# Attention with three rotating banks for the transposed scores and a bank of its own for the small products

## The chip, the cores and the metric

The kernel runs on one core of a Trainium2 chip. What counts is the device time of one execution in microseconds (us). The core has a matrix engine (TensorE, PE in the profile, with its weight loads as PEld), VectorE (DVE), ScalarE (ACT), GpSimd (POOL) and SyncE (SP, here only a queue of transfers). Each runs its own list of instructions in the order in which it was written and waits on semaphores. PSUM, into which TensorE writes, has eight banks of 512 float32 columns.

## What is computed

The block takes 16 images of 64 channels, 56 x 56. An attention over windows comes first, then a long-convolution mixer with a residual. Only the attention concerns the change:

```python
# 49 windows of 8 x 8 pixels per image; the 4 best windows of each by mean q.k
qkv = xw @ qkv_w + qkv_b                       # after a normalisation over channels
r_idx = top_k(q_win @ k_win.T, 4)
k_sel, v_sel = kv_pix[r_idx]                   # 256 keys for the 64 pixels of a window
attn = softmax(einsum('npqhd,npkhd->nphqk', qh * SCALE, kh))   # 8 heads of 8
out = einsum('nphqk,npkhd->npqhd', attn, vh) + lepe            # lepe: 3 x 3 convolution of v
x2 = x + out @ wo_w + wo_b                     # then a second normalisation, for the mixer
```

## The kernel before

Two images form a duo; there are 8. Each image has 7 rows of 7 windows, so a duo has 14 *units* of 7 windows each: `u` counts units in a duo, `g` over all, `w` the window in the unit, `n` windows over all (784). `slot(d, u, ...)` of each engine lists one unit's work; the order across engines comes from semaphores alone, through `hold` (a wait and a count).

Per window TensorE makes the scores twice. `scores(n, half)` puts queries on partitions and keys on columns, two head pairs of 256 keys into bank `half` (0 or 1); VectorE's `row_max` takes the maximum from it. That runs 11 windows ahead (`LEAD`). The maxima of one unit are split in three on GpSimd (`split_max`), transposed on TensorE in window 4 (`TURN`, `transpose_max`), copied by VectorE (`copy_max`) and laid by a transfer as extra rows into the queries, so that `scores_t` yields keys on partitions, maximum already subtracted: 8 products into two of the four banks 2 to 5, two windows in turn. ScalarE takes one exponential of 1024 columns from both banks (line 778) and `weighted` multiplies it with the gathered values into bank 6 (`OB`). Sums of the exponentials travel by transfers through DRAM, are inverted (`invert`), come back spread over partitions (`Rb`), and `normalise` multiplies.

Beside this each duo's units prepare the next duo: in units 0 to 6 (`fresh`) `mean`, `centre`, `variance`, `log_var` and `scale` for a tile; in units 1 to 7 (`behind`) queries, keys and values of the tile before, and `values_t`, the values with pixels on partitions, in two parts that `keep_vt` copies; SyncE stores them all. In units 7 to 13 (`conv`) VectorE makes the 3 x 3 convolution in nine `tap` instructions, placed by `TAPS_AT`, from image rows `VH` that a transfer loads, and `project_conv` and `add_conv` finish it. In unit 8 the best windows are chosen (`window_sums`, `window_qk`, `logits`, `top_windows`). `project` (line 1157) and `add` (line 963) handle the unit before last; `mean2` and `variance2` the second normalisation, in a few units. Units of the last duo have no next duo to prepare.

Half of the small products go into bank 7 (`misc`). The others (`mean`, `variance`, both `values_t`, `project`) and the transposed maxima go into score bank `n % 2`: the first score product of a window is put into the other bank, and the second waits until the small product's reader is done (`turned`). So the order of the halves is 1,0 for even and 0,1 for odd windows.

The lines that the prediction steps through: 1184 (`scores`), 937 (`row_max`), 1202 (`scores_t`), 778 (exponential), 1221 (`weighted`), 1157, 963, 926 and 923 (`tap`), 932 (`add_conv`), 1129 (`values_t`), 1118 (keys), 897 (`window_qk`), 954 (`normalise`), 1144 (`logits`), 1104 (`mean`). The mixer after the attention is not touched.

## Time and profile before

| | |
|---|---|
| time, median of 3 runs | 3727.08 us (3723.25 to 3728.59) |
| the profiled execution | 3719.64 us, of which the span from first to last instruction is 3717.8 |
| busy in the span | PE 2779.8 us (75%), PEld 1800.6 (48%), DVE 2238.8 (60%), ACT 1800.6 (48%), POOL 1539.1 (41%) |
| mean granted TensorE clock | 0.935 of full speed |
| attention loop | first exponential at 335.3 us, last at 2897.1 |

Busy time counts instructions on the engine; waiting, register work and the issue of transfers are not in it. TensorE's ends are modelled, and its products overlap their weight loads, so starts are more trustworthy than ends.

### The profile page before, as it was taken

Reading aid. Unit: us, or ns where it says so; the run is one execution under the profiler, and the core shown is the slowest. Engines: PE = TensorE matmul, PEld = TensorE weight load, DVE = VectorE, ACT = ScalarE, POOL = GpSimd, SP = SyncE. Lnnn points to the kernel's source line nnn. Section 1 sums busy time; section 2 is a strip of 40 time slices with the busy share of each in tenths; the row PEclk is TensorE's granted clock in tenths of the full one; section 3 lists DMA queues with packets and bytes.
Section 4 is the critical chain, followed back from the end, with each engine's and each line's share of the span. In section 5 each row is a group of like instructions: output and inputs, shape, how many; then the busy total and the mean of one; then the engine's idle time right before and its main releaser. Section 6 shows DMA issues by size and latency. Waiting matters only on the chain. (4 is left out here: it accounts for less than half of the span.)

```text
span 3717.8 us, 143329 instructions
## 1 busy us (share of the span) xinstructions
PE 2779.8 (75%) x47952; PEld 1800.6 (48%) x47952; DVE 2238.8 (60%) x3629; ACT 1800.6 (48%) x3516; POOL 1539.1 (41%) x5280
## 2 busy tenths in 40 slices
PE   4505877887787788778778877877777367999955
PEld 1202544554454455445445544544445126777745
DVE  3235678667767866876686677668665253344422
ACT  2202755675575567557556755765555222333300
POOL 1012556556655655665565566556654000000000
PEclk9999999998999999999899999999999677899977
DMA  2341554454465446445544644554421586799889
GB/s 73 102 97 47 158 132 107 123 153 113 101 156 132 105 121 157 115 98 153 130 104 115 158 111 109 147 139 103 93 54 37 78 246 151 154 190 182 175 216 289
DMA packets 828723, 485.57 MB, mean 131 GB/s; under 512 B 570951, under 2 KB 807880, under 8 KB 822888
## 3 DMA queue, kind: packets, MB, share of 16 engines
q1 hardware_dynamic: 765392, 410.37, 45.5%
q10 hardware_dynamic: 62720, 67.46, 7.2%
q8 instruction: 335, 5.49, 0.6%
q14 instruction: 276, 2.26, 0.2%
HBM read 264.44 MB, written 209.19 MB: 127 GB/s over the span
## 5 line engine op out<-in xcount | busy, mean ns | idle before, releaser
L937 DVE TENSOR_REDUCE Mx<-ps 128x2 f32<-128x512 f32 x1568 | 1079.2, 689 | 482.0 <-PE ps L1184 461.3
L778 ACT ACTIVATE Pr<-ps 128x1024 f32<-128x1024 f32 x784 | 802.1, 1023 | 876.4 <-PE ps L1202 859.4
L539 POOL COPY Ksel<-Kexp 96x128 int32 x3136 | 897.2, 324 | 595.1 <-PE ps L1202 466.4
L1184 PE MATMUL ps<-Ksel,Qbd 96*128 96x256 bf16 x3136 | 620.4, 281 | 294.5 <-DVE Mx L937 243.1
L1221 PE MATMUL ps<-Pr,Vsel 128*9 128x64 f32 x25088 | 517.2, 223 | 77.3 <-issue 29.6
L1184 PEld LDWEIGHTS ps<-Ksel,Qbd 96*128 96x128 bf16 x3136 | 221.1, 98 | 704.0 <-issue 666.9
L1221 PEld LDWEIGHTS ps<-Pr,Vsel 128*9 128x9 f32 x25088 | 386.5, 92 | 274.9 <-issue 272.3
L1202 PE MATMUL ps<-Qbd,Ksel 99*128 99x128 bf16 x6272 | 494.1, 223 | 5.1 <-DMA Qbd<-MT 3.3
L1202 PEld LDWEIGHTS ps<-Qbd,Ksel 99*128 99x128 bf16 x6272 | 427.9, 99 | 58.1 <-issue 35.7
L552 POOL COPY Vsel<-Vpx 64x72 f32 x1568 | 432.8, 303 | 43.7 <-issue 38.1
L926 DVE SCALAR_TENSOR_TENSOR XT<-VH,taps,XT 128x448 f32<-128x448 f32 x448 | 338.6, 756 | 8.2
L701 ACT ACTIVATE Vsel<-Vpx 64x72 f32 x1568 | 321.8, 251 | 42.1 <-DMA Vpx<-v_dram 21.9
L1157 PE MATMUL ps<-O,woh 128*64 128x448 f32 x448 | 206.5, 586 | 25.0 <-DVE O L954 24.9
L559 POOL CAST Mb<-Mx 128x28 bf16<-128x28 f32 x112 | 28.6, 255 | 458.4 <-DVE Mx L937 458.4
L1150 PE MATMUL ps<-XT,wo 128*128 128x448 f32 x112 | 67.9, 694 | 140.5 <-DVE XT L926 140.3
L1883 PE MATMUL mps<-Vh,Mbd 35*64 35x128 f32 x4096 | 147.1, 302 | 16.3 <-issue 9.2
L709 ACT ACTIVATE O<-ps 128x512 f32<-128x512 f32 x224 | 121.6, 543 | 68.2 <-PE ps L1221 65.3
L963 DVE TENSOR_TENSOR XP<-XP,ps 64x448 f32<-64x448 f32 x112 | 69.3, 619 | 135.1 <-PE ps L1157 115.4
L1883 PEld LDWEIGHTS mps<-Vh,Mbd 35*64 35x64 f32 x4096 | 134.5, 152 | 27.0 <-issue 27.0
L1768 DVE COPY Gs<-mps 128x512 f32<-128x512 f32 x128 | 88.6, 692 | 75.5 <-PE mps L1883 75.5
L2008 PE MATMUL mps<-E,Y 128*128 128x98 f32 x512 | 79.2, 332 | 70.3 <-DMA Y<-y_dram 70.3
L1901 PE MATMUL mps<-Fw,Sin 128*64 128x128 f32 x1024 | 122.8, 284 | 10.4 <-DVE Gs L1768 9.4
(168 smaller groups left out, 3320.8 us busy)
## 6 DMA issues: line engine op xcount, KB each, us to landing
q_dram<-Pq SPq DMA_DIRECT2D x336, 112.0 KB
k_dram<-Pk SPq DMA_DIRECT2D x336, 112.0 KB, 2.2
Kexp<-k_dram ACTq DMA_DIRECT2D x112, 336.0 KB, 4.2
Qbd<-q_dram SPq DMA_DIRECT2D x224, 168.0 KB, 3.6
Vpx<-v_dram ACTq DMA_DIRECT2D x224, 126.0 KB, 3.3
s_dram<-S SPq DMA_DIRECT2D x8, 2048.0 KB, 13.6
Sin<-s_dram SPq DMA_DIRECT2D x64, 256.0 KB
z_dram<-Zs SPq DMA_DIRECT2D x128, 128.0 KB, 2.3
```

The costliest lines, as they stand in the source:

```text
L539: nc.gpsimd.tensor_copy(dst[:, w, :, k, :], src[:, :, bass.ds(win[k] * (PX // 2), PX // 2)])\
L552: nc.gpsimd.tensor_copy(Vsel[par][half, w, k // 2], Vpx[b][half, bass.ds(win[k], 1)])\
L701: nc.scalar.activation(Vsel[par][half, w, k // 2], Vpx[b][half, bass.ds(win[k], 1)], ACT.Copy).then_inc(v_gathered, 1)
L778: nc.scalar.activation(Pr[k][:].rearrange("q c p h x -> q (c p h x)"), ps[:, ST0 + 2 * k:ST0 + 2 * k + 2, :].rearrange("q a b -> q (a b)") ...
L926: nc.vector.scalar_tensor_tensor(out=out, in0=src, scalar=taps[:, k:k + 1], in1=out, op0=ALU.mult, op1=ALU.add).then_inc(tap_done, 1)
L937: nc.vector.tensor_reduce(Mx[u % 2][:, 2 * half:2 * half + 2, w], ps[:, half, :].rearrange("q (p k) -> q p k", p=2), AX.X, ALU.max).then_i ...
L1157: last_mm = mm(side[bank][C * m:C * m + C, :], woh[:, a, :], O[par][:, :, a, :], start=(a == 0), stop=(a == 1))
L1184: last = mm(ps[:, half, (p % 2) * KEYS:(p % 2) * KEYS + KEYS], query(g, w, p, QROWS), Ksel[g % 2][0:QROWS, w, p, :, :].rearrange("r k x -> ...
L1202: last = mm(ps[:, ST0 + 2 * k + c, p * 128:p * 128 + 128], Ksel[u % 2][0:SROWS, w, p, 2 * c:2 * c + 2, :].rearrange("r k x -> r (k x)"), q ...
L1221: last = mm(ps[32 * j:32 * j + HD + 1, OB, col + 64 * a:col + 64 * a + 64], Vsel[u % 2][:, w, c, h, :], Pr[k][:, c, h // 2, h % 2, :], sta ...
L1883: last = mm(ps[C * h:C * h + C, (2 * n + r) % 4, 128 * e:128 * e + 128], Mbd[rows, n, e, :], Vh[rows, :, h, :], start=True, stop=True)
L1901: mm(ps[0:C, bank, col:col + 128], Sin[:, k, b * C:b * C + C], Fw[:, k, 0:2 * NB], start=True, stop=True)
```

## The change

The transposed scores get three banks (2 to 4) instead of four, and each half (512 columns) is produced, handed over and exponentiated by itself. Bank 5 takes the small products that stood in the score banks; a chain `empty2` of "who used it last" orders them. The score banks 0 and 1 are filled in the order 0,1 in every window but the one with the transposed maxima, which always use bank 0. Small products, and their readers on VectorE and ScalarE, move to other places of the window. The core of the diff:

```diff
+TURNED = (TURN + LEAD) % NWIN
-TAPS_AT = [(0, 1), (0, 1), (0, 1), (1, 1), (0, 1), (1, 1), (1, 0)]
+TAPS_AT = [(0, 0), (1, 1), (0, 1), (1, 1), (0, 1), (1, 1), (1, 0)]
-        ST0, OB, MISC = 2, 6, 7
+        ST0, ST_BANKS, SIDE_BANK, OB, MISC = 2, 3, 5, 6, 7
-        side = [ps[:, b, 0:ROW] for b in range(2)]
+        side = ps[:, SIDE_BANK, 0:ROW]
+        def halves(aw):
+            return (1, 0) if aw == TURNED else (0, 1)
...
 ScalarE, slot:
+                    if w == 3 and behind:
+                        keep_vt(lag, 0, SIDE_BANK)
+                    if w == 4 and behind:
+                        keep_v(lag)
+                    if w == 5 and behind:
+                        keep_vt(lag, 1, SIDE_BANK)
...
-                    hold(act, "act", st_ready, g * NWIN + w + 1)
                     hold(act, "act", pv_done, g * NWIN + w - 1)
-                    nc.scalar.activation(Pr[k][:].rearrange("q c p h x -> q (c p h x)"),
-                                         ps[:, ST0 + 2 * k:ST0 + 2 * k + 2, :].rearrange("q a b -> q (a b)"),
-                                         ACT.Exp, scale=SCALE).then_inc(exp_done, 1)
-                    if w == 1 and behind:
-                        keep_vt(lag, 0, (g * NWIN + w + LEAD) % 2)
-                        second_q(lag)
-                    if w == 5 and behind:
-                        keep_vt(lag, 1, (g * NWIN + w + LEAD) % 2)
-                        second_k(e, u - 1)
+                    for c in range(2):
+                        step = (g * NWIN + w) * 2 + c
+                        hold(act, "act", st_ready, step + 1)
+                        nc.scalar.activation(Pr[k][:, c].rearrange("q p h x -> q (p h x)"),
+                                             ps[:, ST0 + step % ST_BANKS, :],
+                                             ACT.Exp, scale=SCALE).then_inc(exp_done, 1)
...
-                    if w == 4 and behind:
-                        keep_v(lag)
-                    if w == 3 and fresh:
-                        log_var(t, side[(g * NWIN + w + LEAD) % 2])
+                    if w == 4 and fresh:
+                        log_var(t, side)
...
 VectorE, slot:
-                    if w == 0 and fresh:
-                        centre(t, side[n % 2])
-                    if w == 2 and g >= 2:
-                        add(d if u > 1 else d - 1, (u - 2) % UNITS, g - 2, n % 2)
+                    if w == 0 and behind:
+                        rest_q(lag)
+                    if w == 3 and behind:
+                        rest_k(e, u - 1)
...
                     if more:
-                        row_max(n, au, aw, 1 - n % 2)
-                    if w == 0 and behind:
-                        rest_q(lag)
-                    if w == 1 and g >= 2:
-                        normalise(g - 2, u % 2)
+                        row_max(n, au, aw, halves(aw)[0])
+                    if w == 0 and fresh:
+                        centre(t, side)
                     if w == 1 and before is not None:
                         scale2(before[0] * NWIN + before[1])
-                    if w == 2 and behind:
-                        rest_k(e, u - 1)
+                    if w == 2 and g >= 2:
+                        add(d if u > 1 else d - 1, (u - 2) % UNITS, g - 2)
...
                     if more:
-                        row_max(n, au, aw, n % 2)
+                        row_max(n, au, aw, halves(aw)[1])
+                    if w == 0 and g >= 2:
+                        normalise(g - 2, u % 2)
...
 TensorE:
             def scores_t(g, u, w):
-                hold(pe, "pe", exp_done, g * NWIN + w - 1)
                 for c in range(2):
+                    step = (g * NWIN + w) * 2 + c
+                    hold(pe, "pe", exp_done, step - ST_BANKS + 1)
                     for p in range(HP):
-                        last = mm(ps[:, ST0 + 2 * k + c, p * 128:p * 128 + 128],
+                        last = mm(ps[:, ST0 + step % ST_BANKS, p * 128:p * 128 + 128],
...
-                last.then_inc(st_ready, 1)
+                    last.then_inc(st_ready, 1)
...
                     scores_t(g, u, w)
-                    if w == 0 and fresh:
-                        mean(t, side[bank], max_done, place(held, bank))
-                    if w == 1 and behind:
-                        values_t(lag, 0, bank, max_done, place(held, bank))
-                    if w == 2 and g >= 2:
-                        project(g - 2, (u - 2) % UNITS, bank, max_done, place(held, bank))
-                    if w == 3 and fresh:
-                        variance(t, side[bank], max_done, place(held, bank))
...
-                    if w == 5 and behind:
-                        values_t(lag, 1, bank, max_done, place(held, bank))
...
+                    if w == 2 and g >= 2:
+                        project(g - 2, (u - 2) % UNITS, *empty2)
+                        empty2 = (proj_added, g - 1)
                     if more:
-                        scores(n, 1 - bank)
+                        scores(n, halves(aw)[0])
                     if w > 0:
                         weighted(g, u, w - 1)
...
+                    if w == 0 and fresh:
+                        mean(t, side, *empty2)
+                        empty2 = (cen_ready, t + 1)
...
                     if more:
-                        if turned is not None:
-                            hold(pe, "pe", *turned)
-                        scores(n, bank)
+                        if w == TURN:
+                            hold(pe, "pe", mt_copied, g + 2)
+                        scores(n, halves(aw)[1])
+                    if w == 2 and behind:
+                        values_t(lag, 0, SIDE_BANK, *empty2)
+                        empty2 = (vt_sb, lag * 2 + 1)
+                    if w == 3 and fresh:
+                        variance(t, side, *empty2)
+                        empty2 = (std_ready, t + 1)
+                    if w == 4 and behind:
+                        values_t(lag, 1, SIDE_BANK, *empty2)
+                        empty2 = (vt_sb, lag * 2 + 2)
...
```

`mean2` moves behind the second score half as well. Waits of SyncE and GpSimd on `st_ready` count in halves.

## Rows read from the trace of the kernel before

**Rows 1.** Busy time by stretch: bounds, length, busy (instructions) PE, PEld, DVE, ACT, POOL; clock; DMA.
```profile
1363.30:1475.10 111.80, 98.95 (x1683) 61.99 (x1681) 76.18 (x127) 81.16 (x162) 62.61 (x235) 1.00 0.60 153
...
1498.10:1526.60 28.50, 18.54 (x332) 11.33 (x335) 18.12 (x38) 11.06 (x24) 13.27 (x46) 0.88 0.42 103
1526.60:1637.10 110.50, 84.50 (x1593) 51.68 (x1586) 96.30 (x150) 61.03 (x126) 75.47 (x235) 0.98 0.44 105
2668.70:2763.10 94.40, 71.38 (x1565) 46.82 (x1565) 58.15 (x91) 55.66 (x116) 52.80 (x230) 1.00 0.31 66
```

**Rows 2.** Waits, whole span: who waited for whom, us in total, times, longest.
```profile
PE ps L1184 <- DVE Mx L937: 243.1, 439, 1.5
```

**Rows 3.** Timeline, last duo: start, us, engine, line, operation [idle before, releaser].
```profile
2705.18 0.39 PE L1184 MATMUL ps<-Ksel,Qbd 96*128 96x256 bf16 x2
...
2705.72 0.69 DVE L937 TENSOR_REDUCE Mx<-ps 128x2 f32<-128x512 f32 x1 [0.43 <-PE ps L1184]
...
2706.57 0.38 PE L1184 MATMUL ps<-Ksel,Qbd 96*128 96x256 bf16 x2 [0.54 <-DVE Mx L937]
...
2707.02 0.63 PE L1221 MATMUL ps<-Pr,Vsel 128*9 128x64 f32 x32
...
2707.59 0.39 PE L1184 MATMUL ps<-Ksel,Qbd 96*128 96x256 bf16 x2
```

**Rows 4.** Groups by shape, ScalarE, units 2 to 6: busy, mean ns | idle before.
```profile
L778 ACT ACTIVATE Pr<-ps 128x1024 f32<-128x1024 f32 x36 | 36.8, 1023 | 18.9 <-PE ps L1202 17.3 <-issue 1.3
...
L709 ACT ACTIVATE O<-ps 128x512 f32<-128x512 f32 x5 | 3.0, 597 | 0.1
```

**Rows 5.** Timeline, unit 2: transfers that ScalarE's queue issues.
```profile
1382.05 1.23 ACTq L721 DMA_DIRECT2D Vpx<-v_dram  x2
```

**Rows 6.** Timeline, unit 3, TensorE's order in windows 1 and 2.
```profile
1387.35 1.09 PE L1129 MATMUL ps<-wv,Xn 128*64 128x128 f32 x8
...
1389.45 1.02 PE L1118 MATMUL ps<-Xn,wk 128*128 128x448 f32 x2
...
1390.31 0.38 PE L1184 MATMUL ps<-Ksel,Qbd 96*128 96x256 bf16 x2
...
1390.53 0.61 PE L1202 MATMUL ps<-Qbd,Ksel 99*128 99x128 bf16 x8
...
1391.07 1.72 PE L1157 MATMUL ps<-O,woh 128*64 128x448 f32 x4
...
1392.72 0.39 PE L1184 MATMUL ps<-Ksel,Qbd 96*128 96x256 bf16 x2
...
1393.04 0.64 PE L1221 MATMUL ps<-Pr,Vsel 128*9 128x64 f32 x32
1393.05 0.61 DVE L963 TENSOR_TENSOR XP<-XP,ps 64x448 f32<-64x448 f32 x1 [1.51 <-PE ps L1157]
```

**Rows 7.** Groups by shape, VectorE, units 9 to 13.
```profile
L926 DVE SCALAR_TENSOR_TENSOR XT<-VH,taps,XT 128x448 f32<-128x448 f32 x40 | 33.4, 835 | 0.0
...
L932 DVE SCALAR_TENSOR_TENSOR XC<-ps,wob,XC 128x448 f32<-128x448 f32 x6 | 4.1, 684 | 4.8 <-PE ps L1150 4.8
```

**Rows 8.** Timeline, unit 8, the wait for the image rows.
```profile
1505.69 0.45 DVE L923 TENSOR_SCALAR XT<-VH,taps 128x448 f32<-128x448 f32 x1 [5.33 <-DMA VH<-vimg_dram]
1506.06 0.26 DVE L897 TENSOR_SCALAR qw<-ps,bq 128x49 f32<-128x49 f32 x1
...
1506.65 0.37 PE L1144 MATMUL ps<-kw,qw 64*49 64x49 f32 x2 [4.90 <-DVE kw L898]
...
1507.01 1.08 DVE L954 TENSOR_TENSOR O<-O,Rb 128x896 f32<-128x896 f32 x1
...
1508.86 3.25 PE L1157 MATMUL ps<-O,woh 128*64 128x448 f32 x4
```

**Rows 9.** Timeline, unit 0, the mean's input.
```profile
1313.98 1.67 PE L1104 MATMUL ps<-XT,ones 128*128 128x448 f32 x2 [2.67 <-DMA XT<-in_x]
```

**Rows 10.** One line's instructions: ns min/median/max, first and last start.
```profile
L926 DVE SCALAR_TENSOR_TENSOR XT<-VH,taps,XT x448: 576/678/1850, 214.6 to 2625.1; 128x448 f32<-128x448 f32 x150
```

More of the change, by code:

```diff
@@ L268, in place @@
         def place(n, half):
-            return n * 2 + (half == n % 2) + 1
+            return n * 2 + (half ^ (n % NWIN == TURNED)) + 1
+        def halves(aw):
+            return (1, 0) if aw == TURNED else (0, 1)
         def late(d, u, first):
@@ L954, in normalise, with add @@
                 nc.vector.tensor_tensor(flat, flat, Rb[:, :], ALU.mult).then_inc(on_ready, 1)
-            def add(d, u, g, bank):
+            def add(d, u, g):
                 m, i = u // NWIN, u % NWIN
@@ L962, in add @@
                 part = XP[rows, i * ROW:i * ROW + ROW].rearrange("c (y w x) -> c w y x", y=WS, w=NWIN)
[L963 removed]
+                nc.vector.tensor_tensor(part, part, side[rows, :].rearrange("c (w y x) -> c w y x", y=WS, w=NWIN),
                                         ALU.add).then_inc(proj_added, 1)
@@ L1000, in _ @@
             for n in range(LEAD):
-                for half in (1 - n % 2, n % 2):
+                for half in halves(n % NWIN):
                     row_max(n, n // NWIN, n % NWIN, half)
-            copy_max(0, LEAD % 2)
+            copy_max(0)
             def slot(d, u, first, last):
@@ L1076, in _ @@
             normalise(g - 1, 0)
-            add(duos - 1, UNITS - 2, g - 1, 0)
+            add(duos - 1, UNITS - 2, g - 1)
             invert(g)
@@ L1081, in _ @@
             normalise(g, 1)
-            add(duos - 1, UNITS - 1, g, 1)
+            add(duos - 1, UNITS - 1, g)
             centre2(tiles - 1, LAST)
@@ L1150, in project_conv, with project @@
                 mm(misc, wo[:, :], Lp[:, :], start=True, stop=True).then_inc(conv_ready, 1)
-            def project(g, u, bank, s, value):
+            def project(g, u, s, value):
                 m, par = u // NWIN, u % 2
@@ L1176, in scores @@
                 g, w = n // NWIN, n % NWIN
-                if half != n % 2:
+                if half == halves(w)[0]:
                     hold(pe, "pe", k_gathered, n * TOPK + TOPK)
@@ L1247, in _ @@
             for n in range(LEAD):
-                for half in (1 - n % 2, n % 2):
+                for half in halves(n % NWIN):
                     scores(n, half)
-            transpose_max(0, LEAD - 1, LEAD % 2)
+            transpose_max(0, LEAD - 1)
             def slot(d, u, first, last):
@@ L1306, in slot @@
                         weighted(g - 1, (u - 1) % UNITS, LAST)
+                    if w == 0 and fresh:
+                        mean(t, side, *empty2)
+                        empty2 = (cen_ready, t + 1)
+                    if w == 1 and behind:
+                        keys(lag, *empty)
+                        empty = (k_res, lag + 1)
                     if w == 0 and u == NWIN + 1 and not last:
@@ L1311, in slot @@
                         logits(e)
-                    if w == 1 and behind:
-                        keys(lag, *empty)
-                        empty = (k_res, lag + 1)
                     if w == 3 and behind:
```

63 lines of the change are left out of this document (32 added, 31 removed).

## The prediction

> **What bounds the kernel now.** I read the span first, then busy time by stretch, then what ended TensorE's idle time, and last the timeline of one loop turn. One turn of the attention loop (a unit: 7 windows, 112 of them) is cut where its first exponential starts. The stretches of duo 3 and of the last duo [rows 1] give, per unit: units 2 to 6, 111.8/5 = 22.36 us; unit 8, 28.5; units 9 to 13, 110.5/5 = 22.1; units 2 to 6 of the last duo, which have no next duo to prepare, 94.4/5 = 18.88. No engine fills these. In units 2 to 6 TensorE is busy 98.95 of 111.8 and VectorE 76.18; in units 9 to 13 VectorE leads with 96.30 of 110.5; in the last duo nobody passes 71.38 of 94.4. So the loop is held by handshakes on top of two nearly full engines. The largest that ends TensorE's idle time is the row maximum: 243.1 us in 439 waits before the score products of line 1184 [rows 2].
>
> The last duo's timeline shows why [rows 3]. The halves of the scores go to banks 0 and 1 in the order 1,0 then 0,1, so the second half of one window and the first half of the next use the same bank. The product starts at 2705.18, its maximum at 2705.72 (0.54 later), and the same bank's next product only at 2706.57, 0.16 after the maximum ends: 1.39 us from product to product, of which TensorE idles 0.54 although it has the transposed scores to do in between. The zigzag exists because one of the two banks lends itself in each window to a small product (mean, projection and so on), whose reader must finish before the second half can be written.
>
> **The change part by part.**
>
> *Bank order.* With the small products gone from banks 0 and 1, both halves go 0,1,0,1, and a product waits for a maximum a whole window old. Only the window with the transposed maxima keeps the order 1,0, so 2 of 7 round trips stay. They stand behind the variance product in window 3 and the second value product in window 4 in units that have them, and are bare in the last duo.
>
> *Three banks, half exponentials.* The exponential of 1024 columns takes 1.023 us; a 512-column copy on the same engine 0.597 [rows 4]. No row has a 512-column exponential: between 0.51 (half of 1.023) and 0.60. I take 0.60, as the copy has the same shape and source, so 7 x (2 x 0.597 - 1.023) = 1.2 us more ScalarE time per unit. In units 2 to 6 ScalarE is busy 81.16/5 = 16.2, issues up to 1.23 us of transfers [rows 5] and, as an estimate, half of that once more, so 19.2 after the change against 22.4: covered, by 3 us. If the cover is gone, it is a rival below. In return the first half starts about 0.3 us earlier. The second half's product now waits for the first exponential of the window before, a window sooner than with four banks; queued behind it on TensorE are both score products and the weighted sum.
>
> *Small products in bank 5.* The same instructions, later in the window, each waiting for the previous user of one bank. I lay out unit 3's successor with start-to-start times of unit 3 [rows 6]: a score half 0.22 to 0.32, transposed scores 0.54 (1390.53 to 1391.07), projection 1.65, a 448-column product 0.86 (1389.45 to 1390.31), and from the last duo the weighted sum 0.57 (2707.02 to 2707.59); the value product is 1.09 for four windows. TensorE's work is then 7 x 1.65 = 11.6 for the windows, 5 x 0.86 for mean, variance, keys, values and queries, 1.65, about 1.9 for the two value products and 0.2 for the transpose: 19.6 us. Waits that stay, in order of time: the maximum of window 0 behind the normalisation chain, about 0.1; the first value product for the `add` that frees bank 5 (projection, score half, maximum 0.69, add 0.61): 0.8; the second for the logarithm behind two exponentials and the values copy: 0.65; the queries for `scale` behind the last maximum: 0.3. Sum 21.5, taken as 21.6: **0.76 us** less per unit than 22.36. Bounds: 0 (the new waits eat all) to 1.8 (they vanish).
>
> Behind the `add` wait stand the next window's transposed scores; behind the logarithm likewise. ScalarE's copies of the value products and of the values move ahead of the exponential: what queues behind them is that exponential, and SyncE's store of the value tile, with the stores of the image values, queries, keys and the image load of unit 8 queued behind it on SP. GpSimd's gathers wait for the same transposed scores as before, counted in halves; they lose nothing.
>
> *Units 9 to 13* are VectorE's: 96.30/5 = 19.26 busy. Its wait for the convolution's projection stays, 4.8/6 = 0.8 [rows 7]; leftovers I put at 0.85 (variance chain, small gaps). That makes 20.9, so **1.2** less than 22.1 (0.5 to 1.8). The taps lose no instruction, only their places: 9 before, 9 after.
>
> *Units 7 and 8.* In unit 8 VectorE stands 5.33 us before the first tap for the image rows, and TensorE 4.90 for the `kw` that VectorE has queued behind that tap; the projection then runs at the lower of the two clocks, 3.25 against 1.72 [rows 6, 8]. The tap moves one window back: normalisation 1.08, two small adds of 0.26 and a maximum 0.69 get ahead of it, 2.3 us of the wait filled. `kw` is no longer behind it, so the logits go on; I give 2.0 for VectorE's later wait for that slow projection, and 0.7 in unit 7 as in units 2 to 6. **5.0** together (2 to 6.5).
>
> *Units 0 and 1.* The mean waits 2.67 us for its input at the very front of the window [rows 9]. Now a score half (0.32) and the weighted sum (0.57) go first: **0.9**. Unit 1 gains 0.3, as its second variance chain starts later.
>
> *Last duo.* Windows of 1.65, the projection 1.65, transpose 0.2, bare round trips of 0.6 twice: 14.6; the split of the maxima on GpSimd ahead of the transpose adds about 0.6. So 15.2 against 18.88, 3.7 less; over 14 units, some with late products, I take **3.2** (1.8 to 3.9).
>
> Sum: 7 duos x (5 x 0.76 + 5 x 1.2 + 5.0 + 1.2) = 7 x 16.0 = 112, and 14 x 3.2 = 45: 157 us. The profiled execution has a span of 3717.8 and took 3719.64 in all; the median of the runs is 3727.08, 0.2% above it. 3719.6 - 157 = 3563, on the median's scale 3570.
>
> **A rule against this change.** Taps average 835 ns in units 9 to 13 [rows 7], while the shortest tap of the kernel takes 576 [rows 10]: 0.26 us each, 2.1 per unit, is spent beside GpSimd's gathers. The Trainium skill (SBUF — State Buffer, section Who interferes with whom) says that a VectorE instruction with two SBUF inputs and a GpSimd instruction that reads SBUF hold the shared read port one at a time. The taps read VH and XT, the gathers read SBUF, and the spread from 576 to 1850 ns agrees. What denser orders would cost by that is the third rival.
>
> **The rivals.**
>
> 1. *Slower: ScalarE in the ring.* In units 1 to 7 three copies (0.69, 0.59, 0.48 estimated from the copy rows) now stand ahead of an exponential and wait for TensorE, and with three banks TensorE waits for that exponential half a window sooner. If every one is exposed with its half exponential: 1.76 + 3 x 0.6 = 3.6 us per unit, 49 units, 176 us, against 123 us from the other stretches. 3719.6 + 53, so 3780. It decides from 2.5 us exposed per unit. Against it: 3 us of slack on ScalarE in these units, and exponentials that mostly wait for TensorE. Chance 0.08.
> 2. *New waits replace old ones.* The add and logarithm waits take all of units 1 to 7, units 9 to 13 gain half, units 7 and 8 only 2.0: 7 x (0.9 + 3.0 + 2.0) + 45 = 86, so 3640. For it: TensorE is 98.95 of 111.8 already. Chance 0.17.
> 3. *The port.* The taps' excess doubles when VectorE leaves fewer gaps: 35 x 2.1 = 74 us back, 3645. For it: units 9 to 13 have the gathers at their densest. Against: GpSimd waits too in these units (75.47 busy of 110.5). Chance 0.09.
> 4. *The round trip isn't the last duo's limit.* If ScalarE or GpSimd holds it at 18.9, the 45 us don't come: 3615. Against: the idle gap of 0.54 stands in each window. Chance 0.08.
>
> **How the numbers follow.** Forecast 3570, its own range 3520 to 3620, chance 0.52; still faster, 0.06. Rivals as above. The range 3500 to 3660 takes in the forecast, rivals 2 to 4 up to their far ends and leaves out rival 1 and the tails, some 0.15. About 0.2% (7 us) can be told from no change. Slower by more: rival 1, 0.08. Within: the far ends of rivals 2 and 3, 0.05. Faster: 0.87.
>
> **What the profile would show.** Right: waits of line 1184's products for the row maximum under 100 us in total; units of 15 to 16 us in the last duo, 21.6 in units 2 to 6, 21 in 9 to 13, 24 to 25 in unit 8; half exponentials near 0.60. Wrong: transposed scores waiting for exponentials (rival 1), value products idle for over 1.5 us per unit on the add or the logarithm (rival 2), taps near 1.1 us (rival 3), or a last duo still near 19 (rival 4).

## The result, and the profile after

The changed kernel takes 3584.51 us (median of 4 runs, 3562.07 to 3595.58) against 3725.16 us (3721.75 to 3728.59) for the kernel before beside it: a ratio of 0.9615, 95% interval 0.9564 to 0.9665. A repeat of 6 runs gave 3571.74 against 3721.82, ratio 0.9581 (0.9553 to 0.9609). The prediction of 3570 us, range 3500 to 3660, holds. Its terms don't all hold, and they are taken one by one below.

The profiled execution took 3562.07 us. The top of its page: span, then busy time, share and instructions of each engine.

```profile
span 3560.2 us, 145374 instructions
PE 2720.7 (76%) x47952; PEld 1775.1 (50%) x47952; DVE 2234.4 (63%) x3629; ACT 1835.6 (52%) x4300; POOL 1565.2 (44%) x5280
```

Apart from the exponential (784 more ScalarE instructions) the counts are those of before, and no engine passes 76%: most of the time came out of waiting. Of the 157.6 us that the span lost, TensorE's idle time gave 98.5. Its busy time gave the other 59.1, for the same 47952 products at the same mean granted clock (0.935 before, 0.934 after). Its ends are modelled, and how much of a handover the profile counts as busy time wasn't settled. The groups of instructions of the whole span (busy, mean ns of one | idle before, releaser) name the wait; the first two lines are the row maximum and its product, the third the half exponential.

```profile
L946 DVE TENSOR_REDUCE Mx<-ps 128x2 f32<-128x512 f32 x1568 | 1070.0, 686 | 423.4 <-PE ps L1193 416.8
...
L1193 PE MATMUL ps<-Ksel,Qbd 96*128 96x256 bf16 x3136 | 629.0, 283 | 76.8 <-DVE Mx L946 65.9
...
L791 ACT ACTIVATE Pr<-ps 128x512 f32<-128x512 f32 x1568 | 850.4, 594 | 526.2 <-PE ps L1211 507.2
```

The score products' wait for the maximum, 243.1 us in [rows 2], is 65.9 now. Busy time by stretch answers to [rows 1]: units 2 to 6, unit 8, units 9 to 13 of duo 3, and units 2 to 6 of the last duo (bounds, length, busy PE, PEld, DVE, ACT, POOL, clock, DMA).

```profile
1308.33:1417.02 108.69, 95.68 (x1653) 60.71 (x1653) 77.28 (x126) 81.86 (x196) 65.21 (x234) 1.00 0.61 155
1442.06:1469.07 27.01, 21.63 (x325) 13.38 (x323) 18.26 (x38) 11.52 (x31) 14.71 (x46) 0.72 0.46 120
1469.07:1574.40 105.33, 84.29 (x1600) 52.25 (x1598) 92.66 (x150) 63.47 (x161) 75.21 (x235) 0.98 0.45 108
2550.60:2630.84 80.24, 67.96 (x1564) 46.06 (x1557) 56.09 (x92) 57.14 (x150) 55.54 (x225) 1.00 0.37 78
```

The last duo's five units fell from 94.4 to 80.24 us. TensorE's busy time in them fell from 71.38 to 67.96, so of the 14.2 us gained 10.7 were idle time. Units 2 to 6 fell from 111.8 to 108.69 only, and TensorE idles for 13.0 of it, as long as before (12.9). What fell there is its busy time, 98.95 to 95.68: new waits took the place of the old ones in full, which the experiments come back to.

The last duo's timeline, in the stretch that answers to [rows 3] (start, us, engine, line, operation, [idle before, releaser]):

```profile
2571.92 0.39 PE L1193 MATMUL ps<-Ksel,Qbd 96*128 96x256 bf16 x2
...
2572.46 0.69 DVE L946 TENSOR_REDUCE Mx<-ps 128x2 f32<-128x512 f32 x1 [1.73 <-PE ps L1193]
...
2572.81 0.39 PE L1193 MATMUL ps<-Ksel,Qbd 96*128 96x256 bf16 x2
...
2573.04 0.61 PE L1211 MATMUL ps<-Qbd,Ksel 99*128 99x128 bf16 x8
...
2573.49 0.38 PE L1193 MATMUL ps<-Ksel,Qbd 96*128 96x256 bf16 x2
2573.56 1.08 ACT L791 ACTIVATE Pr<-ps 128x512 f32<-128x512 f32 x2 [1.70 <-PE ps L1211]
```

The product at 2571.92 fills bank 0, its maximum runs at 2572.46, and bank 0's next product starts at 2573.49 without an idle time before it. In between stands the product of the other bank, at 2572.81, where TensorE stood idle for 0.54 us before the change. Two half exponentials in a row last 1.08 us together.

To place the gain I cut each kernel's timeline where the first exponential of a unit starts and averaged the units over duos 0 to 6 (last duo: units 2 to 6, and all 14). All figures are us per unit; loop is from the first to the last exponential.

| kernel | loop | u0 | u1 | u2-6 | u7 | u8 | u9-13 | last u2-6 | last all |
|---|---|---|---|---|---|---|---|---|---|
| before | 2561.7 | 25.76 | 25.19 | 22.44 | 23.94 | 29.54 | 22.16 | 18.87 | 19.25 |
| change | 2421.0 | 23.67 | 23.58 | 21.79 | 23.24 | 26.48 | 21.10 | 16.05 | 17.22 |
| change, repeated | 2428.5 | 24.11 | 23.63 | 21.73 | 23.19 | 26.49 | 21.15 | 17.06 | 17.57 |
| old order | 2597.6 | 27.81 | 25.74 | 23.93 | 23.64 | 26.08 | 21.95 | 19.10 | 19.22 |
| half exponentials alone | 2562.0 | 25.87 | 24.63 | 22.20 | 23.15 | 29.96 | 22.56 | 19.17 | 19.29 |
| old places | 2443.3 | 24.20 | 23.35 | 21.03 | 23.60 | 30.16 | 21.68 | 15.99 | 17.07 |
| old places, new taps | 2391.3 | 23.96 | 23.48 | 20.97 | 24.70 | 25.40 | 21.01 | 16.36 | 17.10 |
| old tap place | 2466.1 | 24.98 | 23.60 | 21.86 | 22.92 | 30.02 | 21.34 | 16.52 | 17.40 |
| short taps | 2412.5 | 25.01 | 23.59 | 21.78 | 22.04 | 26.60 | 20.65 | 17.15 | 17.64 |
| turn in window 5 | 2598.8 | 23.47 | 24.38 | 23.81 | 24.43 | 26.15 | 23.77 | 15.88 | 17.45 |
| copy early | 2417.1 | 23.17 | 23.45 | 21.44 | 23.50 | 26.61 | 21.31 | 16.77 | 17.43 |
| add first | 2418.0 | 24.88 | 22.99 | 21.51 | 22.67 | 26.56 | 21.11 | 16.75 | 17.60 |
| copy early, add first | 2395.8 | 22.61 | 22.72 | 21.25 | 23.29 | 26.77 | 21.10 | 16.63 | 17.55 |
| and rest_k early | 2381.1 | 23.50 | 22.84 | 20.76 | 22.76 | 27.28 | 21.08 | 16.23 | 17.29 |

The loop got 140.7 us shorter in the profiled execution. That the medians differ by as much (3725.16 - 3584.51 = 140.65) is chance: the profiled execution was the fastest of its four, and 157.6 us faster than the profiled one before. What it gained beyond the loop lies mostly behind it, in the mixer that the change doesn't touch (820.7 us before, 807.8 after, 819.6 in the repeat); 3.9 lie ahead of it. So the sum is judged against the loop.

### The profile page after: what moved, and what is told of

Its sections match the earlier page's. It is cut to its first block and busy times, and to the rows that moved or that the text cites. A ratio compares the mean times of both kernels' runs of the same rounds, so it can differ in the third digit from the quotient of the medians.

```text
span 3560.2 us, 145374 instructions
## 1 busy us (share of the span) xinstructions
PE 2720.7 (76%) x47952; PEld 1775.1 (50%) x47952; DVE 2234.4 (63%) x3629; ACT 1835.6 (52%) x4300; POOL 1565.2 (44%) x5280
## 5 line engine op out<-in xcount | busy, mean ns | idle before, releaser
L544 POOL COPY Ksel<-Kexp 96x128 int32 x3136 | 937.4, 337 | 490.5 <-PE ps L1211 366.4
L791 ACT ACTIVATE Pr<-ps 128x512 f32<-128x512 f32 x1568 | 850.4, 594 | 526.2 <-PE ps L1211 507.2
L1193 PE MATMUL ps<-Ksel,Qbd 96*128 96x256 bf16 x3136 | 629.0, 283 | 76.8 <-DVE Mx L946 65.9
L557 POOL COPY Vsel<-Vpx 64x72 f32 x1568 | 415.6, 291 | 41.3 <-issue 34.5
L1193 PEld LDWEIGHTS ps<-Ksel,Qbd 96*128 96x128 bf16 x3136 | 229.9, 100 | 373.2 <-issue 321.8
L1138 PE MATMUL ps<-wv,Xn 128*64 128x128 f32 x784 | 117.4, 295 | 61.5 <-DVE XP L972 30.4
L692 ACT ACTIVATE Vt<-ps 64x512 f32<-64x512 f32 x112 | 59.8, 534 | 200.2 <-PE ps L1138 200.2
L714 ACT ACTIVATE O<-ps 128x512 f32<-128x512 f32 x224 | 122.2, 546 | 72.4 <-PE ps L1230 71.1
L528 POOL TENSOR_TENSOR Sq<-Cen 128x448 f32<-128x448 f32 x56 | 54.9, 980 | 230.3 <-DVE Cen L866 230.3
L963 DVE TENSOR_TENSOR O<-O,Rb 128x896 f32<-128x896 f32 x112 | 145.7, 1301 | 4.4 <-DMA Rb<-rsums_dram 4.4
L1138 PEld LDWEIGHTS ps<-wv,Xn 128*64 128x64 f32 x784 | 91.2, 147 | 97.7 <-issue 97.7
```

Of the source, the lines that this page charges most:

```text
L544: nc.gpsimd.tensor_copy(dst[:, w, :, k, :], src[:, :, bass.ds(win[k] * (PX // 2), PX // 2)])\
L557: nc.gpsimd.tensor_copy(Vsel[par][half, w, k // 2], Vpx[b][half, bass.ds(win[k], 1)])\
L791: nc.scalar.activation(Pr[k][:, c].rearrange("q p h x -> q (p h x)"), ps[:, ST0 + step % ST_BANKS, :], ACT.Exp, scale=SCALE).then_inc(exp_ ...
L963: nc.vector.tensor_tensor(flat, flat, Rb[:, :], ALU.mult).then_inc(on_ready, 1)
L1138: last = mm(out[:, :, w % 4, :], Xn[:, w * PX:w * PX + PX], wv[:, :], start=True, stop=True)
L1193: last = mm(ps[:, half, (p % 2) * KEYS:(p % 2) * KEYS + KEYS], query(g, w, p, QROWS), Ksel[g % 2][0:QROWS, w, p, :, :].rearrange("r k x -> ...
```

## The experiments

**The changed kernel, repeated.** No edit.

> The changed kernel once more, as the measure for the others on the same chip. In the two profiles the attention loop (first to last exponential) went from 2561.7 to 2421.0 us, 140.7 us, and what comes after it from 820.7 to 807.8. If the change acts only in the loop, the loop is again 2421 within 8 us, and the rest goes with the chip's own spread: 3575 to 3595 in all. If the mixer after it gains too, the rest stays at 808 and the whole near 3562.

Ratio 0.9581 (0.9553 to 0.9609). The loop is within 8 us of the first profile's and what comes after it is back at 819.6, so the change acts in the loop; the median came out 3 us under the expected range. All stages agree with the first profile within 0.5 us per unit but one: units 2 to 6 of the last duo took 17.06 instead of 16.05. The same stretch, by busy time:

```profile
2551.72:2637.01 85.29, 73.14 (x1532) 49.34 (x1531) 55.28 (x91) 57.26 (x150) 54.92 (x224) 0.92 0.34 73
```

Its granted clock is 0.92 where it was 1.00, and TensorE is 5 us longer busy with the same work; its idle time is nearly the same (12.3 and 12.2 us). A difference of 1 us in this stretch is the clock's and tells nothing of an edit.

**The old order of the halves**, everything else as in the change (bank 5 included):

```diff
-            return n * 2 + (half ^ (n % NWIN == TURNED)) + 1
+            return n * 2 + (half == n % 2) + 1
-            return (1, 0) if aw == TURNED else (0, 1)
+            return (1 - n % 2, n % 2)
```

`halves` takes the window `n` here, and the transposed maxima go into bank `n % 2`.

> The changed kernel with the old order of the score halves (1,0 for even, 0,1 for odd windows) and the transposed maxima in the second bank; the small products stay in bank 5. Theory (the round trip product-maximum-product on one bank was the lost time): waits of the score products for the row maximum are back above 200 us from 66, units 2 to 6 of the last duo at 18.5 us or more from 16.05, and the loop some 65 us longer (2 us in 14 units, 0.5 in 70). Rival (what counts is that the small products no longer stand between two score products, and where they stand): the loop within 15 us of 2421.

Ratio 1.0024 (1.0009 to 1.0040), 3734.15 us: the whole gain is gone. The loop is 170 us longer than in the repeat, far more than the 65 expected, as units 2 to 6 lost 2.2 us each and not 0.5. Waits of TensorE in its whole span (total, times, longest):

```profile
PE ps L1193 <- DVE Mx L946: 276.4, 397, 4.1
```

So three banks, half exponentials, bank 5 and the new places bring nothing together without the order; they are what allows it. Units 0 to 6 are even slower than before (23.93 against 22.44 in units 2 to 6), with the new places' waits on top of the old round trip: TensorE waits 1.85 us per unit for the maximum there, and still 0.62 each for the `add` and for a copy. The round trip costs more than the idle time shows: against the repeat, TensorE's idle time per unit rose from 2.56 to 4.05, and its busy time from 19.17 to 19.88. Unit 8 keeps its gain, units 7 and 9 to 13 a little of theirs. The old order with the small products in bank 5 but at their old places wasn't run, so what bank 5 is worth by itself isn't shown. The Trainium skill (Perfetto Trace Analysis, section Matmuls) says that independent groups of matmuls should rotate through PSUM banks, so that the evacuation of one overlaps the next. Both orders use two banks in turn; this pair of runs shows that what matters is the distance between two uses of one bank, a half or a whole window.

**Half exponentials alone**, in the kernel before, with its four banks:

```diff
-                    nc.scalar.activation(Pr[k][:].rearrange("q c p h x -> q (c p h x)"),
-                                         ps[:, ST0 + 2 * k:ST0 + 2 * k + 2, :].rearrange("q a b -> q (a b)"),
-                                         ACT.Exp, scale=SCALE).then_inc(exp_done, 1)
+                    for c in range(2):
+                        hold(act, "act", st_ready, (g * NWIN + w) * 2 + c + 1)
+                        nc.scalar.activation(Pr[k][:, c].rearrange("q p h x -> q (p h x)"),
+                                             ps[:, ST0 + 2 * k + c, :],
+                                             ACT.Exp, scale=SCALE).then_inc(exp_done, 1)
```

> The kernel before with nothing but the exponential cut in two halves of 512 columns, each handed over by itself, in its four banks. Theory: neutral; two halves back to back span 1.08 us against 1.02 in the profile after, and ScalarE has slack: loop 2562 within 10 us, ratio to before 0.997 to 1.003. Rival 1 (ScalarE in the ring): 20 us or more longer. Third reading (the earlier handover is itself a gain): 15 us or more shorter.

Ratio 0.9991 (0.9974 to 1.0009): no change. Yet its stages differ from those of the kernel before, by 0.2 to 0.4 us per unit in the means over five units and by 0.8 in unit 7. Smaller differences in the stage table say little unless a wait bears them out. The exponential's group:

```profile
L779 ACT ACTIVATE Pr<-ps 128x512 f32<-128x512 f32 x1568 | 850.9, 595 | 789.4 <-PE ps L1203 769.8
```

One half takes 595 ns, yet ScalarE's busy time for exponentials rose only from 784 x 1.023 = 802 us [rows 4] to 850.9: 49 us over 784 windows, 0.06 each. Two halves of 595 one after the other would be 0.17 more than one of 1023; the pair in the timeline above lasts 1.08, so they overlap by 0.11. The Trainium skill (ScalarE: Activation LUTs, section What ACT_TABLE_LOAD costs) gives about 93 ns of overlap for instructions of this kind back to back, which the pair bears out.

**Old places.** Three banks, bank 5 and the new order, but small products, their readers and the taps where they stood before the change:

```diff
-TAPS_AT = [(0, 0), (1, 1), (0, 1), (1, 1), (0, 1), (1, 1), (1, 0)]
+TAPS_AT = [(0, 1), (0, 1), (0, 1), (1, 1), (0, 1), (1, 1), (1, 0)]
```

On TensorE `mean`, `values_t`, `project` and `variance` stand right behind `scores_t` again, in windows 0, 1 and 5, 2 and 3; on ScalarE `keep_vt`, `keep_v` and `log_var` behind the exponentials; on VectorE `centre` and `add` ahead of the first maximum, `normalise` in window 1, `rest_q` and `rest_k` between the maxima.

> The changed kernel with its three banks, its bank 5 and its order of halves, but each small product, its readers and the taps at their places of the kernel before. Theory (bank order first, places second): the last duo keeps 16 to 16.5 us in units 2 to 6, unit 8 goes back towards 28.5 as the first tap stands ahead of kw again, units 2 to 6 lose up to 0.5; the loop 2440 to 2475. Rival (the places do it): the loop back at 2540 or more, the last duo near 18.9.

Ratio 0.9645 (0.9621 to 0.9669), 3593.67 us. The order, with the banks that allow it, gives nearly everything: 118 us of the loop, of 133 in the repeat. Units 2 to 6 are 0.7 us *better* than with the new places (21.03 against 21.73), where up to 0.5 of loss was expected. What the new places bring is in unit 8 (30.16 against 26.49) and units 9 to 13 (21.68 against 21.15).

**Old tap place**, in the change:

```diff
-TAPS_AT = [(0, 0), (1, 1), (0, 1), (1, 1), (0, 1), (1, 1), (1, 0)]
+TAPS_AT = [(0, 1), (0, 1), (0, 1), (1, 1), (0, 1), (1, 1), (1, 0)]
```

> The changed kernel with the taps at their places of before, nothing else. Theory: the first tap stands ahead of kw again, unit 8 goes to 28.5 or more from 26.5 and TensorE waits about 4 us per duo for kw; units 9 to 13 within 0.2 of 21.1 (VectorE has the same work): loop 2440 to 2450. Rival (the gain in unit 8 came from the bank order): unit 8 stays below 27.2.

One run, 3614.35 us. Unit 8 is back at 30.02, which is 25 of the 37.6 us that the loop is longer than in the repeat (some 20 to 30 were expected in all). Its duo 3, for VectorE and TensorE, answers to [rows 8]:

```profile
1472.54 0.45 DVE L932 TENSOR_SCALAR XT<-VH,taps 128x448 f32<-128x448 f32 x1 [5.14 <-DMA VH<-vimg_dram]
```

```profile
1473.49 0.37 PE L1153 MATMUL ps<-kw,qw 64*49 64x49 f32 x2 [5.99 <-DVE kw L907]
```

The change, with the tap one window later, has in the same place:

```profile
1446.12 0.67 PE L1153 MATMUL ps<-kw,qw 64*49 64x49 f32 x4 [1.11 <-DVE kw L907]
...
1448.00 2.84 PE L1166 MATMUL ps<-O,woh 128*64 128x448 f32 x4
...
1450.28 0.45 DVE L932 TENSOR_SCALAR XT<-VH,taps 128x448 f32<-128x448 f32 x1 [3.71 <-DMA VH<-vimg_dram]
...
1454.44 0.64 POOL L564 CAST Mb<-Mx 128x28 bf16<-128x28 f32 x1 [5.00 <-DVE Mx L946]
...
1458.18 0.30 PE L1201 MATMUL ps<-identb,Mb 128*84 128x128 bf16 x1 [2.94 <-POOL Mb L570]
```

So all of unit 8's gain is the tap's place; old places, with the old taps too, has 30.16. It gives some of it back: the projection still runs mostly at the lower clock level (2.84 us at a granted clock of 0.60, against 3.25 at 0.50 before and 1.72 at 1.00). And VectorE still stands 3.71 for the image rows. The row maxima queue behind that tap, GpSimd's split waits 5.00 for one of them, and the transposed maxima wait 2.94 for the split.

**Old places with the new taps**, and `normalise` where the change has it: the two parts that helped, taken together.

> As oldplaces (small products and readers where the kernel before has them, three banks, bank 5, order 0,1), but with the taps' places and the normalisation's place of the change. In the runs so far the old places gave 21.0 us in units 2 to 6 against 21.7, but 30.2 against 26.5 in unit 8 and 21.7 against 21.1 in units 9 to 13. Theory (the two effects are separate: in units 2 to 6 the new places bring the waits for add, logarithm and the copy of the output bank; in units 8 to 13 the tap and the normalisation do the good): 21.0 in units 2 to 6, 26.5 in unit 8, 21.1 in 9 to 13, loop about 2400, ratio near 0.952. Rival (one hangs on the other): units 2 to 6 at 21.7 or unit 8 at 30, loop 2420 or more.

Ratio 0.9475 (0.9448 to 0.9501), 3533.33 us: better than the change, by 1% of the kernel before, and the loop is as expected (2391.3 for about 2400). Unit 8 did better than the 26.5 expected, but unit 7 lost 1.5, 24.70 against 23.19 in the repeat. TensorE's waits in units 2 to 6 of duo 3 show why; first the change:

```profile
PE ps L1138 <- DVE XP L972: 3.1, 5, 0.6
PE ps L1230 <- ACT O L714: 3.0, 5, 0.6
PE ps L1131 <- DVE Rk L893: 1.9, 2, 1.2
PE ps L1138 <- ACT Rs L645: 1.7, 4, 0.4
PE ps L1123 <- DVE Xn L872: 1.4, 5, 0.3
```

and then this kernel:

```profile
PE ps L1191 <- DVE Mx L944: 1.8, 4, 0.5
PE ps L1199 <- DVE Mx L944: 1.7, 2, 0.9
PE ps L1121 <- DVE Xn L870: 1.5, 5, 0.3
PE ps L1228 <- POOL Vsel L557: 0.7, 2, 0.5
```

Over five units the change waits for the `add` (L972), for the copy of the weighted sums (L714), for `rest_k` (L893) and for the logarithm (L645); at the old places these four are gone, and some waits for the maximum are back. The price of the new places is these waits; the runs with one wait removed at a time, below, bear that out.

**Short taps**: taps 4 and 7 of each convolution on one of 56 columns (that part of the convolution is left out).

```diff
+                    if k in (4, 7):
+                        src, out = src[:, 0:1, :], out[:, 0:1, :]
```

> The changed kernel with two of the nine taps (4 and 7) cut to one column in 56, so that this part of the convolution is left out; VectorE has about 1.1 us less per unit in units 7 to 13 and nothing else changes. Theory (units 9 to 13 are VectorE's): they go from 21.1 to 20.0 to 20.3, the loop 35 to 45 us shorter. Rival (TensorE or GpSimd sets their pace): under 0.4 per unit.

One run, 3550.03 us. The taps of the change and of this kernel, by group:

```profile
L935 DVE SCALAR_TENSOR_TENSOR XT<-VH,taps,XT 128x448 f32<-128x448 f32 x448 | 335.8, 750 | 8.2
```

```profile
L937 DVE SCALAR_TENSOR_TENSOR XT<-VH,taps,XT 128x448 f32<-128x448 f32 x448 | 291.4, 650 | 8.2
```

In the 35 units 9 to 13 the eight taps took 0.73 us less per unit than in the repeat (6.30 to 5.57), not the 1.1 expected: the two short ones still take 0.27 each, and the six full ones 0.84 instead of 0.82. The units lost 0.50 (21.15 to 20.65), more than the rival's 0.4 and less than the theory's 0.8 to 1.1. So up to two thirds of VectorE's time there is on the path; part of the 0.50 can be the clock, granted at 0.98 against 0.96.

**The turn in window 5**: the transposed maxima one window later, the split on GpSimd unmoved, so that it has a window more.

```diff
-TURN = 4
+TURN = 5
-                    if w == TURN - 1 and not (last and u == UNITS - 1):
+                    if w == 3 and not (last and u == UNITS - 1):
                         split_max(g + 1)
```

> The changed kernel with the transposed maxima one window later (window 5 instead of 4), while GpSimd splits them in window 3 as before. In the last duo TensorE waits about 1 us per unit for the split, in unit 8 about 2 us. Theory (this wait is part of why the last duo came out at 16 to 17 us and not at 15.2): it goes, the last duo's units 2 to 6 fall by 0.5 to 1 us, units 9 to 13 by up to 0.4, loop 15 to 30 us shorter. Rival (the rows of the maxima now reach the queries too late, or the gap was hidden anyway): no gain, or transposed scores waiting for the transfer.

Ratio 1.0027 (0.9999 to 1.0056): the gain of the change is gone. In the last duo the wait for the split is gone and TensorE idles 2.05 us per unit instead of 2.43 (units 2 to 6); the 15.88 by itself says little, as the clock moves this stretch by more. Units 1 to 7 and 9 to 13 lost, by 0.75 to 2.6 us each. `rest_k` and the inversion of the sums wait in the whole span:

```profile
DVE rsums L958 <- DMA sums<-O: 96.3, 41, 4.6
PE ps L1131 <- DVE Rk L893: 74.1, 42, 3.7
```

against 38.5 and 26.6 in the change. The transfer that lays the maxima into the queries now comes a window later on SyncE's queue, and what it delays there would account for it; that is read from the order, not tried. Units 9 to 13, which have no `rest_k`, lost by the clock: over duos 0 to 6 it was granted at 0.79 there, against 0.96 in the repeat. Duo 3, this kernel:

```profile
1544.65:1663.51 118.86, 102.30 (x1597) 60.98 (x1595) 92.54 (x150) 63.19 (x160) 75.97 (x239) 0.79 0.41 99
```

and the repeat of the change:

```profile
1470.29:1573.57 103.28, 82.19 (x1598) 51.16 (x1596) 92.58 (x150) 63.31 (x161) 74.36 (x235) 1.00 0.47 112
```

VectorE's busy time is the same, TensorE needs 102.30 instead of 82.19 us for the same products at a granted clock of 0.79, part of the stretch at the lower of the two levels (1.2 instead of 2.4 GHz). The trace shows where: the clock falls once in each of the 35 units 9 to 13 (in 9 of them in the repeat), 1.7 to 3.1 us after the product that transposes the maxima. One of these falls, at 1631.2, by busy time and in TensorE's timeline:

```profile
1621.20:1631.20 10.00, 7.82 (x171) 4.75 (x169) 9.91 (x18) 5.37 (x15) 6.93 (x23) 1.00 0.59 120
1631.20:1641.20 10.00, 9.30 (x93) 5.27 (x94) 5.47 (x8) 3.77 (x8) 5.06 (x19) 0.50 0.22 59
```

```profile
1628.62 0.22 PE L1201 MATMUL ps<-identb,Mb 128*84 128x128 bf16 x1 [0.37 <-DVE Mx L946]
1629.75 0.38 PE L1193 MATMUL ps<-Ksel,Qbd 96*128 96x256 bf16 x2 [0.91 <-DVE Mx L946]
1630.36 0.63 PE L1230 MATMUL ps<-Pr,Vsel 128*9 128x64 f32 x32 [0.23 <-issue]
1631.70 1.83 PE L1178 MATMUL ps<-Sq,ones 128*128 128x448 f32 x2 [0.71 <-POOL Sq L533]
```

With the turn in window 5 the waits around the transposed maxima and the one ahead of `variance2` (L1178) put four idle times in a row, and the fall is among them. That they bring the clock down is a reading; no run moved them apart with all else kept.

**Two of the change's waits, one at a time and together, and a third.** *Copy early*, on ScalarE:

```diff
                     if w == 4 and fresh:
                         log_var(t, side)
+                    if w == 4:
+                        copy_o(g, u % 2, 0)
+                    if w == 4 and fresh:
                         inv_std(t)
...
-                    if w == 4:
-                        copy_o(g, u % 2, 0)
```

> The changed kernel with one edit on ScalarE: in window 4 the copy of the weighted sums of the first four windows stands ahead of the inverse of the deviation instead of behind it and behind the issue of the next values' gathers. In the changed kernel TensorE's weighted sum of window 4 waits 0.61 us per unit for that copy in units 2 to 6, a wait that the prediction did not have. Theory A (that wait is on the path): it falls below 0.2, units 2 to 6 fall from 21.75 by 0.3 to 0.5, all units 1 to 6 together 10 to 20 us, so 3555 to 3575 us. Theory B (the time is taken by the next wait in line, the second value product's for the logarithm): the wait goes and units 2 to 6 stay within 0.1 of 21.75, the time within 7 us of 3580.

*Add first*, on VectorE:

```diff
+                    if w == 2 and behind and g >= 2:
+                        add(d if u > 1 else d - 1, (u - 2) % UNITS, g - 2)
                     if w == 3 and behind:
                         rest_k(e, u - 1)
...
-                    if w == 2 and g >= 2:
+                    if w == 2 and g >= 2 and not behind:
                         add(d if u > 1 else d - 1, (u - 2) % UNITS, g - 2)
```

> The changed kernel with one edit on VectorE: in units 1 to 7 the sum of the projection into the image rows (add) stands ahead of the first row maximum of window 2 instead of behind it. The prediction priced the first value product's wait for it at 0.8 us per unit; the changed kernel shows 0.62. Theory A (the step of the prediction is right and the wait is on the path): it falls below 0.2, units 2 to 6 fall by 0.3 to 0.5 from 21.75, the time to 3555 to 3575 us. Theory B (the maximum that now comes 0.6 later delays the score products, which wait for it instead): waits of the score products for the maximum rise by 0.3 us or more per unit and the time stays within 7 us of 3580.

Both together:

> Both edits, on ScalarE and on VectorE, in one kernel. Theory A (two waits, each on the path by itself): units 2 to 6 lose 0.7 to 1.0 us and come to the 21.0 that the small products at their old places show, so some 3545 to 3555 us. Theory B (they share one slack, or VectorE's own work is next): units 2 to 6 lose no more than the better of the two edits alone, so within 7 us of it.

And both with `rest_k` back between the maxima of window 2:

```diff
-                    if w == 3 and behind:
-                        rest_k(e, u - 1)
...
                         scale2(before[0] * NWIN + before[1])
+                    if w == 2 and behind:
+                        rest_k(e, u - 1)
```

> The kernel with both edits, and rest_k (the second part of the keys on VectorE) back between the two row maxima of window 2, ahead of invert, where it stood before the change. With both waits gone the values' wait for rest_k grew from 0.33 to 1.00 us per unit in units 2 to 6, and VectorE stands 1.41 us per unit at invert, just ahead of rest_k, for the sums that come by transfer. Theory A (invert's transfer holds rest_k, and with it the values): the wait falls below 0.2, units 2 to 6 come from 21.25 to 20.5 to 20.8, the time from 3551 to 3530 to 3540 us. Theory B (TensorE's and VectorE's own work is next, as TensorE's idle time is only 1.90 per unit): the wait goes, units 2 to 6 stay above 21.0 and the time within 7 us of 3551.

| kernel | time, us | ratio to before | wait for add | for copy | for rest_k | u2-6 |
|---|---|---|---|---|---|---|
| change, repeated | 3571.74 | 0.9581 (0.9553 to 0.9609) | 0.62 | 0.61 | 0.33 | 21.73 |
| copy early | 3557.07 | 0.9549 (0.9515 to 0.9583) | 0.62 | 0 | 0.67 | 21.44 |
| add first | 3567.27 | 0.9583 (0.9553 to 0.9613) | 0 | 0.60 | 0.69 | 21.51 |
| both | 3551.43 | 0.9561 (0.9508 to 0.9613) | 0.01 | 0 | 1.00 | 21.25 |
| and rest_k early | 3522.70 | 0.9464 (0.9439 to 0.9489) | 0 | 0 | 0 | 20.76 |

Waits are us per unit in units 2 to 6 of duos 1 to 6. Each edit takes its whole wait, 0.6, but shortens the unit by half of that or less (0.29 and 0.22, where 0.3 to 0.5 was expected of each) and leaves the rest to `rest_k`; the two add up (0.48, not the 0.7 that was expected of them). The ratios of these three overlap with the change's, so for them the stage table, not the time, is the evidence. With `rest_k` ahead of the inversion its wait is gone too, the units lose 0.49 of the 1.00, and now the time shows it: the last interval lies wholly below the change's. In the whole span, with both edits and then with all three:

```profile
DVE rsums L959 <- DMA sums<-O: 59.2, 33, 3.1
PE ps L1134 <- DVE Rk L894: 54.7, 37, 2.6
```

```profile
DVE rsums L959 <- DMA sums<-O: 57.0, 33, 5.7
PE ps L1134 <- DVE Rk L894: 12.5, 7, 1.8
```

The inversion waits as long for the sums' transfer as it did, 57 us, but `rest_k` no longer stands behind it. In units 2 to 6 of duo 3 this kernel is 103.63 us long with TensorE busy for 97.45:

```profile
1290.60:1394.23 103.63, 97.45 (x1690) 62.35 (x1687) 77.93 (x127) 81.75 (x195) 66.80 (x234) 0.98 0.63 161
```

It has the lowest time of all kernels here, lower than the 3530 to 3540 expected; against old places with new taps the intervals overlap.

## Why the prediction held, and where its steps missed

The sum of 157 us was to come off 3719.6 in the profile's scale, the loop gave 140. By stages:

| stage | predicted, us | loop showed |
|---|---|---|
| units 2 to 6 | 35 x 0.76 = 27 | 35 x 0.65 = 23 |
| units 9 to 13 | 35 x 1.2 = 42 | 35 x 1.06 = 37 |
| units 7 and 8 | 7 x 5.0 = 35 | 7 x 3.76 = 26 |
| units 0 and 1 | 7 x 1.2 = 8 | 7 x 3.70 = 26 |
| last duo | 14 x 3.2 = 45 | 14 x 2.03 = 28 |
| sum | 157 | 140 |

That the forecast came so near is in part luck: units 0 and 1 gave 18 us more than they were priced at, the other stages 35 less.

*The bound.* Confirmed as a whole: with the old order alone the entire gain is lost. By stages it is not the only price: unit 8's gain is the tap's and stays with the old order.

*Units 2 to 6.* The size held, by two errors against each other: work of 19.6 us and waits of 1.85 were priced, the profile has 19.2 busy and 2.6 idle. The prediction listed the waits that would stay as add 0.8, logarithm 0.65, `scale` 0.3; measured 0.62, 0.41, 0.30. It missed that moving `log_var` and `inv_std` to window 4 puts them ahead of the copy of the weighted sums on ScalarE (0.61 us on TensorE), and that `rest_k` in window 3 stands behind an inversion that waits for a transfer (0.37). It also took the new places for the price of the new order. They are not: old places with the new order take 21.03. It asked what queues behind ScalarE's copies (the exponential, SyncE's stores), but not what queues behind these two.

*Units 9 to 13.* The size is right, 1.06 against 1.2, and VectorE is the busiest engine there. The parts of the sum are not: 19.26 busy and 1.65 idle were priced, and over duos 0 to 6 VectorE is busy 18.66 and idle 2.44 (before 18.94 and 3.22). With the old order 0.8 of the gain goes, with the old places 0.5. That VectorE paces these units short taps support, in one run.

*Units 7 and 8.* The mechanism is the tap's place, as predicted. Unit 7 shows its 0.7, but half exponentials alone, which gain nothing, show 0.8 there, so it is no evidence. The terms for unit 8, 2.3 us of the wait filled and 2.0 for VectorE's later wait for the projection, gave 3.06, not 4.3. VectorE's wait for the image rows fell from 5.33 to 3.71 and TensorE's for `kw` from 4.90 to 1.11 in duo 3, and the wait for the split took 2.94 back.

*Units 0 and 1.* The step that failed most. The prediction gave them only the mean's place (0.9) and a later variance chain (0.3). The mean's place is worth 0.1 to 0.5, and TensorE's six waits for its input fell only from 14.3 to 13.3 us in all. Without the order the two units are 27.81 and 25.74, with the order and the old places 24.20 and 23.35: it was the round trip here too. In unit 0 TensorE waits 1.78 us for the maximum before, 0.87 after and 2.61 with the old order. The clock takes a part in unit 0 that isn't separated: granted at 0.90 before, 0.94 in the change, 0.92 in the repeat and 0.85 with the old order.

*Last duo.* Over-priced: 3.2 per unit against 2.03. In the clean units 2 to 6 the sum of 14.6 and of 0.6 for the split should have been 16.05. The split is 4.6 us in the five units, 0.9 each instead of 0.6, and the gathered values add 0.6 each, which the prediction didn't have:

```profile
PE ps L1201 <- POOL Mb L570: 4.6, 5, 1.0
PE ps L1230 <- ACT Vsel L706: 2.9, 6, 0.6
PE ps L1193 <- DVE Mx L946: 2.7, 5, 0.5
PE ps L1230 <- ACT Pr L791: 1.2, 5, 0.3
```

The other units gained less: 0 and 1 fell by 1.0 from 20.6, 9 to 12 by 2.1 from 20.4 (at a granted clock of 1.00, against 0.96 before), and the very last took 2.9 more, at a granted clock of 0.79. In the repeat the last was at full clock, and units 2 to 6 were not.

*Half exponentials.* 0.60 for one was right (594 ns), 1.2 us more per unit was not: 7 x 0.06 = 0.4, as the two overlap. It cost nothing, as the cover was there.

*The rivals.* ScalarE in the ring: transposed scores waited 2.4 us for exponentials in the whole span, so no. New waits in place of old ones: in units 2 to 6 they came in full, as TensorE idles 2.59 us per unit after and 2.57 before; that the units got shorter all the same is its busy time. The other stages of duos 0 to 6 gained more than this rival gave them. The port: taps in units 9 to 13 take 0.79 us on average over duos 0 to 6, after the change as before it. The Trainium skill (SBUF — State Buffer, section Who interferes with whom) says that a VectorE instruction with two SBUF inputs contends with a GpSimd instruction that reads SBUF. That a denser order makes this dearer no run here shows. Another limit in the last duo: no, it fell to 16.05.

## What to carry to other kernels

Count how far apart two uses of one buffer are, not how many buffers there are: an order of 1,0,0,1 makes each of two banks wait for its reader at once, and giving up a bank elsewhere to undo that was worth 4%. When instructions move to make room, list what each is moved past on its engine, reader and unrelated work alike: here a copy and a `rest_k` that the prediction didn't have cost 1.0 us per unit, on top of 1.3 for the waits that were foreseen. And when one wait is taken away, look which one grows: half or more of each 0.6 us went to the next in line until that was moved as well.

## What was not expected of the hardware

TensorE's granted clock moved stages by more than most of the edits did. In the kernel with the turn in window 5 units 9 to 13 of duo 3 were granted 0.79 and took 15 us more than at 1.00 with the same work, though TensorE was idle for less of them, 16.6 against 21.1 us. A unit of the last duo cost 1 us more in one execution of the same kernel than in another, again with the clock (0.92 against 1.00). With the turn in window 5 the clock fell at the same place of every one of these units, where several short waits stand in a row, the longest 0.91 us in the timeline shown; what lowers it wasn't tried. So an edit that brings waits together may cost more than their length. And two exponentials of 512 columns cost 1.08 us together, 0.06 more than one of 1024.
